# Four mask steps in four slots of the period instead of one block

## What was changed

The step MASK becomes four steps MK0 to MK3, each with one VectorE instruction. In the steady order MK0 stands ahead of H1A and the dispatches D0 to D3, MK1 behind T2 in F6, MK2 behind F7, and MK3 at the start of the next period behind F0 and T1. Each waits for the one selection of the group before that reads its buffer, and each selection waits for its own mask (the semaphore now counts four to a group), with one semaphore increment more between two waits of VectorE. In the order of the first groups, and ahead of the program, the four steps stand together. The lines of VectorE's work are otherwise the same.

```diff
@@ -234,14 +234,14 @@
 
 
         ALL = 1000
-        ORDER = [("F", 0), ("T1", 0), ("LOG", 2), ("EARLY", 3), ("X1", 1), ("MIX", 14), ("NY", 1), ("LOAD", 0), ("EVA", 0),
+        ORDER = [("F", 0), ("T1", 0), ("MK3", 0), ("LOG", 2), ("EARLY", 3), ("X1", 1), ("MIX", 14), ("NY", 1), ("LOAD", 0), ("EVA", 0),
                  ("F", 1), ("LG", 2), ("EV1", 0), ("EV2", 0), ("E0", 0), ("NB", 1), ("MIX", 4),
                  ("F", 2), ("E1", 0), ("EV3", 0), ("RA", 2), ("HX", 2), ("CP0", 0), ("MIX", ALL),
                  ("F", 3), ("CP1", 0), ("E2", 0), ("H2A", 1),
                  ("F", 4), ("E3", 0), ("PREF", 2), ("CP2", 0), ("GT", 2), ("H2B", 1), ("MIX", ALL), ("ADJ", -1),
-                 ("F", 5), ("CP3", 0), ("SLOT", 2), ("MIX", ALL), ("H1A", -1), ("D0", 2), ("D1", 2), ("D2", 2), ("D3", 2),
-                 ("F", 6), ("LIST", 2), ("MIX", 4), ("T2", 1), ("PADS", 2), ("MIX", 8), ("TANH", 0),
-                 ("F", 7), ("H2T", 1), ("OUT", 0), ("LROW", 2), ("NX", -2), ("H1B", -1), ("MASK", -1), ("LISTB", 2),
+                 ("F", 5), ("CP3", 0), ("SLOT", 2), ("MIX", ALL), ("MK0", -1), ("H1A", -1), ("D0", 2), ("D1", 2), ("D2", 2), ("D3", 2),
+                 ("F", 6), ("LIST", 2), ("MIX", 4), ("T2", 1), ("MK1", -1), ("PADS", 2), ("MIX", 8), ("TANH", 0),
+                 ("F", 7), ("H2T", 1), ("OUT", 0), ("LROW", 2), ("NX", -2), ("MK2", -1), ("H1B", -1), ("LISTB", 2),
                  ("MIX", 8)]
 
         FIRST_ORDER = [("EVA", 0), ("WARM", 10), ("T1", 0), ("LOAD", 0), ("EARLY", 3), ("X1", 1), ("MIX", ALL), ("LOG", 2),
@@ -249,10 +249,10 @@
                        ("EV3", 0), ("HX", 2), ("MIX", 2), ("CP1", 0), ("ADJ", -1), ("E2", 0), ("MIX", ALL), ("MIX", ALL),
                        ("H2A", 1), ("RA", 2), ("E3", 0), ("PREF", 2), ("GT", 2), ("CP2", 0), ("MIX", ALL), ("CP3", 0),
                        ("SLOT", 2), ("H2B", 1), ("MIX", 6), ("LIST", 2), ("H1A", -1), ("D0", 2), ("D1", 2), ("D2", 2), ("D3", 2),
-                       ("TANH", 0), ("T2", 1), ("MIX", 8), ("PADS", 2), ("MASK", -1), ("H2T", 1), ("WARM", 10), ("OUT", 0),
+                       ("TANH", 0), ("T2", 1), ("MIX", 8), ("PADS", 2), ("MK0", -1), ("MK1", -1), ("MK2", -1), ("MK3", -1), ("H2T", 1), ("WARM", 10), ("OUT", 0),
                        ("H1B", -1), ("NX", -2), ("MIX", ALL), ("LROW", 2), ("LISTB", 2)]
 
-        AT_START = ("ADJ", "MASK", "H1A", "H1B", "NX", "WARM", "MIX", "F")
+        AT_START = ("ADJ", "MK0", "MK1", "MK2", "MK3", "H1A", "H1B", "NX", "WARM", "MIX", "F")
         LAST_S = (TILES - 1 + DEPTH + TLAG) // (2 * TPG)
 
         def walk(fn, s, first, last, done):
@@ -741,7 +741,7 @@
 
 
                     act.wait_ge(s_adj[b], s * 16 + 16)
-                    wait(act, s_mask, u)
+                    wait(act, s_mask, u * KINDS)
                     nc.scalar.activation(adjb[:, :], adji[b][:, :], ACT.Copy).then_inc(s_adjb, 1)
                 if step == "H2T":
                     wait(act, s_t2, u + 1)
@@ -912,10 +912,12 @@
                 wait(dve, s_e, u * KINDS + k + 1)
                 if k == 0:
                     wait(dve, s_lk, u)
-                    wait(dve, s_mask, u + 1)
+                    wait(dve, s_mask, u * KINDS + 1)
                     v.tensor_tensor(sel, bE[:, 0, :], pen[:, :], ALU.add).then_inc(s_sel, 1)
                 else:
                     wait(dve, s_sel, u * KINDS + k)
+                    apart(dve)
+                    wait(dve, s_mask, u * KINDS + k + 1)
                     apart(dve)
                     v.copy_predicated(sel, mask[:, k - 1, :], bE[:, k % 2, :]).then_inc(s_sel, 1)
                 yield
@@ -1072,13 +1074,14 @@
                     v.tensor_reduce(pfirst[:, :], prun[:, :], X, ALU.add).then_inc(s_padi, 1)
                     dve.wait_ge(s_padi, 4)
                     v.tensor_copy(pslot[:, :], pfirst[:, :]).then_inc(s_padi, 1)
-                if step == "MASK":
+                if step in ("MK0", "MK1", "MK2", "MK3"):
+                    k = int(step[2])
                     wait(dve, s_adjb, u + 1)
-                    wait(dve, s_sel, u * KINDS)
-                    v.tensor_scalar(pen[:, :], adjb[:, :], 1.0, NEG, ALU.not_equal, ALU.mult)
-                    for k in range(1, KINDS):
-                        last = v.tensor_single_scalar(mask[:, k - 1, :], adjb[:, :], float(k + 1), ALU.is_equal)
-                    last.then_inc(s_mask, 1)
+                    wait(dve, s_sel, (u - 1) * KINDS + k + 1)
+                    if k == 0:
+                        v.tensor_scalar(pen[:, :], adjb[:, :], 1.0, NEG, ALU.not_equal, ALU.mult).then_inc(s_mask, 1)
+                    else:
+                        v.tensor_single_scalar(mask[:, k - 1, :], adjb[:, :], float(k + 1), ALU.is_equal).then_inc(s_mask, 1)
                 if step == "SLOT":
                     chains.append(places(s, b))
                 if step == "F":
@@ -1123,7 +1126,8 @@
             in_turn([norm_b(-1, 0)])
             in_turn([statistics(0, 1, 1)])
             in_turn([norm_b(-1, 1), constants()])
-            body("MASK", 0, 0, None)
+            for k in range(KINDS):
+                body(f"MK{k}", 0, 0, None)
             program(dve, body)
```

## The computation

```python
# x: (128, 128, 128) f32, adj: (128, 128, 128) int32 (0 or 1 here; values 1 to 4 select a kind)
def gnn(h, adj, a0, a1, a2, a3, bias):
    e_of = lambda a: leaky(einsum('bid,bjd->bij', h * a[:, 0], h))
    e0, e1, e2, e3 = e_of(a0), e_of(a1), e_of(a2), e_of(a3)
    alpha = where(adj == 1, e0, -max)
    alpha = where(adj == 2, e1, alpha)
    alpha = where(adj == 3, e2, alpha)
    alpha = where(adj == 4, e3, alpha)
    return einsum('bij,bjd->bid', sigmoid(alpha), h) + bias

def ffn(x, gate_w, gate_b, w1, w2, w3):          # 16 experts, hidden 256
    probs = softmax(x @ gate_w + gate_b)
    top_probs, top_idx = top_k(probs, 2)         # renormalised to a sum of 1
    expert_out[e] = (silu(x @ w1[e]) * (x @ w2[e])) @ w3[e]
    return sum over the two chosen experts of gate * expert_out

x = x + gnn(layernorm(x), adj, ...)
x = x + ffn(layernorm(x), ...)
```

## Baseline

| | |
|---|---|
| time, median of 3 runs | 803.4 us (799.18 to 803.89) |
| the profiled execution's own time | 800.01 us |
| its span | 798.2 us |
| TensorE matmul busy | 698.0 us (87%) |
| TensorE weight load busy | 547.2 us (69%) |
| ScalarE busy | 595.5 us (75%) |
| VectorE busy | 586.2 us (73%) |
| GpSimd busy | 538.4 us (67%) |
| mean granted TensorE clock | 0.956 |

### Profiler output for the unedited kernel

How to read it: one execution, slowest core, us unless ns; L and a number is a source line. 1 busy time by engine, 2 the same in 40 slices (tenths; PEclk the granted TensorE clock), 3 DMA queues, 4 the chain that set the end, 5 groups by cost and what they waited for, 6 DMA issues and landing times.

```text
span 798.2 us, 23336 instructions
## 1 busy us (share of the span) xinstructions
PE 698.0 (87%) x4707; PEld 547.2 (69%) x4740; DVE 586.2 (73%) x2815; ACT 595.5 (75%) x1426; POOL 538.4 (67%) x553
## 2 busy tenths in 40 slices
PE   4767799999999999999999999999999987499920
PEld 3666677877777777777777777777777655266610
DVE  6798988888888777787887788887787643066636
ACT  4666688888888888888888888888888655277720
POOL 2045567777777777777777777777777777657630
PEclk9898999999999999999999999999999999799965
DMA  5741333333333333333323333333322222599959
GB/s 142 298 160 64 95 95 105 104 105 105 108 103 103 103 99 102 100 102 98 104 84 100 96 102 100 105 103 104 91 81 79 81 78 81 167 293 329 310 180 357
DMA packets 78751, 104.06 MB, mean 130 GB/s; under 512 B 15856, under 2 KB 52720, under 8 KB 78048
## 3 DMA queue, kind: packets, MB, share of 16 engines
q1 hardware_dynamic: 57072, 59.06, 25.4%
q0 software_dynamic: 17008, 35.90, 12.5%
q10 hardware_dynamic: 4608, 8.39, 2.8%
HBM read 57.97 MB, written 45.32 MB: 129 GB/s over the span
## 4 chain that ended last, share of the span: by engine, by line
PE 43%; issue 18%; POOL 16%; DMA 13%; DVE 6%; SPq 2%; ACT 2%; POOLq 0%; DVEq 0%; ACTq 0%
PE bH L651 15%; POOL dispatched L495 10%; PE bO L662 8%; POOL expert_rows L509 5%; PE bE L545 5%; DMA dispatched<-hx,slot 5%; DMA xg<-dispatched 4%; PE bXH L643 4%; PE bXH L639 3%; PE bE L561 3%; PE bR L581 2%; DMA al_h2T<-expert_rows 2%; SPq L422 1%; DVE sel_lk L920 1%; PE bO L561 1%
## 5 line engine op out<-in xcount | busy, mean ns | idle before, releaser
L509 POOL DMA_INDIRECT expert_rows<-yo,xg x271 | 281.7, 1039 | 98.1 <-issue 77.0
L495 POOL DMA_INDIRECT dispatched<-hx,slot x256 | 249.8, 976 | 130.0 <-issue 84.4
L651 PE MATMUL bH<-w,xh 128*128 x542 | 280.2, 599 | 0.3 <-issue 0.3
L662 PEld LDWEIGHTS bO<-w3s,xh 128*128 128x128 f32 x1084 | 163.5, 192 | 134.6 <-issue 133.1
L1090 DVE TENSOR_TENSOR hid<-sl,bH 128x256 f32<-128x256 f32 x271 | 112.2, 415 | 107.5 <-ACT sl L763 97.0
L662 PE MATMUL bO<-w3s,xh 128*128 x1084 | 166.7, 277 | 2.1 <-ACT yo L767 1.6
L763 ACT ACTIVATE sl<-bH 128x256 f32<-128x256 f32 x271 | 103.6, 382 | 70.0 <-PE bH L651 66.9
L759 ACT ACTIVATE xh<-bXH 128x384 f32<-128x384 f32 (+1 forms) x274 | 132.1, 482 | 27.6 <-PE bXH L643 21.0
L545 PE MATMUL bE<-sc,hT 128*128 128x128 f32 x1024 | 139.1, 282 | 8.5 <-ACT sc L690 4.0
L545 PEld LDWEIGHTS bE<-sc,hT 128*128 128x128 f32 x1024 | 128.4, 198 | 11.6 <-issue 6.1
L767 ACT ACTIVATE yo<-bO,xg 128x128 f32<-128x128 f32 x271 | 99.5, 367 | 28.5 <-DMA expert_rows<-yo,xg 7.8
(11 more groups left out here) (124 smaller groups left out, 827.6 us busy)
## 6 DMA issues: line engine op xcount, KB each, us to landing
xg<-dispatched SPq DMA_DIRECT2D x271, 65.0 KB
xall<-in_x SPq DMA_DIRECT2D x32, 256.0 KB
adji<-in_adj_t SPq DMA_DIRECT2D x32, 256.0 KB
sc<-expert_rows SPq DMA_DIRECT2D x16, 512.0 KB
out_x<-xall ACTq DMA_DIRECT2D x32, 256.0 KB, 5.1
expert_rows<-yo,xg POOLq DMA_INDIRECT x271, 2.2
w<-in_w SPq DMA_DIRECT2D x4, 1024.0 KB, 6.9
dispatched<-hx,slot POOLq DMA_INDIRECT x256, 2.3
```

The source lines that it names most:

```text
L495: nc.gpsimd.indirect_dma_start(out=xs[:, :], out_offset=bass.IndirectOffsetOnAxis(ap=slot[b][:, n:n + 1], axis=0), in_=hx[b][:, n * ROW:(n ...
L509: nc.gpsimd.indirect_dma_start(out=y[:, :], out_offset=bass.IndirectOffsetOnAxis(ap=xg[o % RING][:, D:D + 1].bitcast(U32), axis=0), in_=yo ...
L651: nc.tensor.matmul(bH[h_ % 2][:, :], xh[h_ % 2][:, 0:P], w12[:, bass.ds(e * (2 * HID), 2 * HID)], start=True, stop=True).then_inc(s_hp, 1)
L662: last = nc.tensor.matmul(bO[:, 0:D], xh[(c - 1) % 2][:, (1 + h) * P:(2 + h) * P], w3s[:, bass.ds(e * (2 * D) + h * D, D)], start=(h == 0) ...
```

## Forecast, written ahead of the run

GpSimd's chain of indirect DMAs was taken to bound, TensorE only a little behind. Of about 12 us excess on GpSimd, 0.25 to 0.3 us in each of 23 periods, about 6.5 us off 803.4, gave 797 us, range 789 to 804.

## On the chip

The kernel needs nearly the same time, 0.42% more.

The changed kernel takes 805.1 us (median of 20 runs) against 802.5 us for the kernel before (20 runs): ratio 1.0042, 95% interval 1.0021 to 1.0062. It is slower, by 0.4%, where 797 us was forecast: a small difference, but its interval lies clear of 1. Its profiled execution took 803.75 us, with a span of 802.0 us.

What follows compares the result with a forecast made beforehand.

Steps and rivals of the forecast that it cites:

- The change adds waits and semaphore increments to an engine with slack.: On VectorE, with 20% to spare: no work removed, a four-conversion block (0.41 + 0.68 us) taken apart, additions given no cost.
- The block holds GpSimd off until it ends.: One scatter a period takes 1.47 or 1.48 us, not 0.97; excess 0.54 us a period, about 12 us on GpSimd.
- Split, each conversion can still hold a scatter up, for 0.15 us a period.: On GpSimd, pauses of at most 0.27 to 0.41 us at random phase cost 0.15 us, leaving a 20.5 us period.
- TensorE needs 20.2 us a period and takes part of the gain; 0.25 to 0.3 us are left.: In the steady part, TensorE's 20.2 us plus small gaps limits the gain to 0.25 to 0.3 us in each of 23 periods.
- All four conversions fall on the sensitive moment of a scatter, 815 us.: Rival: phases repeat, so conversions cost 1.2 us instead of 0.54, about 815 us; chance of over 1% slower 0.07.

## Review

### Why the prediction was wrong

The prediction was 797 us; the changed kernel took 805.1 us, 0.42% more than before. The right part was the gain; the missed part was a cost that the sum did not have. In what follows an iteration is one pass of the loop body, two periods; the loop makes nine, and its branch goes back eight times.

**Main cause.** The change adds 58 instructions to VectorE's code ahead of the loop and 12 to its loop body (334 to 346). With that the loop body no longer stays with VectorE from one iteration to the next: VectorE stands idle for 2.9 to 3.1 us at the loop's branch, each of the eight times, while instructions come in by DMA (42 packets of instructions from 220 to 600 us, 4 before). That the place of the code does it is shown. The kernel before, with nothing but 58 idle semaphore increments ahead of its first operation, got a stretch of 3.2 to 3.7 us and took 820.7 us, 2.3% more; with 40 of them it had no stretch and took 807.6 us. The changed kernel with 100 increments ahead lost the stretch: its iteration fell from 42.67 to 41.25 us, and it took 801.5 us although the increments delayed its start by 7 us. That the body must not cross more than one boundary of units of about 256 instructions is worked out from where it began and ended in eight kernels; it fits them all.

**"The change adds waits and semaphore increments to an engine with slack."** The prediction gave these additions no cost, because VectorE was busy for 80% of the time only. This is the step that failed. VectorE's slack does absorb their time: with all the waits, and the code moved clear by 100 increments, an iteration takes 41.25 us; with one wait for all four masks, and so six instructions fewer in the body, 41.22. But they were priced only as time on the engine and not as code in a loop. The idle stretch costs 1.42 us an iteration (42.67 less 41.25), since TensorE runs on for a while and then waits 0.5 to 0.8 us for VectorE's product `hid`, and GpSimd for the slots. Over eight iterations that is about 11 us. It accounts for the miss: the changed kernel moved clear took 801.5 us, less the 7 us of its late start, plus 11, is 805.5.

**"The block holds GpSimd off until it ends."** The prediction had it that four conversions back to back made one indirect DMA of GpSimd 0.5 us longer in each period. Borne out. In the steady part the mean scatter fell from 1035 to 971 ns. With the four steps put together again, and all their waits kept, DMAs of 1.47 to 1.70 us came back at the block. The Trainium skill, page "SBUF — State Buffer", section "SBUF: two separate sides", says that a VectorE operation in a mode that uses both ports locks GpSimd out of the port pair they share, so that it cannot write the descriptors of its DMAs. The traces agree with that for the block: the long DMA spans the fp32 penalty and the three bf16 masks. They do not show it for one conversion alone, as the next step tells. The time of that kernel, 816.2 us, is no measure of the long DMAs: its loop still had the idle stretch, TensorE waited 1.4 to 1.7 us for `hid`, and in seven of eight iterations its granted clock then fell to 0.50 for 3.4 us. The one iteration without the fall took 42.75 us, those of the changed kernel 42.67.

**"Split, each conversion can still hold a scatter up, for 0.15 us a period."** Too high. In the changed kernel a conversion of 0.27 to 0.43 us and an indirect DMA overlapped 72 times between 220 and 600 us, early, in the middle and late in the DMA, and none of those DMAs took more than 1.02 us. The mean of 996 ns in the kernel with one wait for all masks, (996 - 971) x 149 = 3.7 us in 380, is as large as the estimate, 0.2 us a period, but by chance: its one long DMA an iteration (1.31 to 1.34 us) meets another operation of VectorE and no conversion.

**"TensorE needs 20.2 us a period and takes part of the gain; 0.25 to 0.3 us are left."** Right in what is left, wrong in the 20.2. With four slots and one wait for all masks an iteration takes 41.20 us over seven intervals, the kernel before 41.82 over the same seven: 0.31 us a period. In the two kernels shifted by increments without getting the stretch it is 41.25 against 41.81, 0.28 a period. TensorE is busy for 378.0 of 380 us: it bounds at 20.6 us. The matmuls' busy time in the trace before, 97% of the stretch, was too low a measure of what TensorE needs. The kernel with one wait took 794.9 us, ratio 0.9889 (0.9848 to 0.9930): the gain that was forecast is there as soon as the code lies well.

**"All four conversions fall on the sensitive moment of a scatter, 815 us."** This rival had the split conversions cost GpSimd 1.2 us a period and not 0.54; its 815 us is 0.66 us more in 18 periods, and in the 23 in which the gain was counted it would be 819. It was the wrong one. The time did end on the other side, but with GpSimd's DMAs as short as forecast.

What stays open: the exact size of the unit in which code is held (256 instructions, two of them, or 128, three and a little more), why the stretch is 2.7 us in one kernel and 3.7 us in another, and why TensorE waits longer for `hid` where the four conversions stand together. The loop gives 5 to 6 us of the 8.7 by which the medians of the kernel before and of that with one wait differ (803.6 and 794.9 us); where the rest arises was not looked into. The two profiled spans differ by less (798.2 and 794.4 us), but the first is among the shorter of its kernel's 23 (796.0 to 806.3) and the second the longest of six.

### What to carry to other kernels

Count instructions, not only microseconds, when a change adds waits or increments to an engine inside or ahead of a long loop: 58 increments ahead of the loop cost an otherwise unchanged kernel 2.3%. Signs of it are an idle stretch put down to issue at the loop's line, once an iteration at the same instruction, and a jump in the packets of the instruction queue inside the loop. The cure is fewer instructions (one wait for all masks in place of four gave 794.9 us), not more slack. Look at TensorE's granted clock too, before a difference between two kernels with such a stretch is put down to the change between them.

### What the runs showed of the hardware

- A loop body of 334 VectorE instructions was held in full or fetched anew in each iteration depending on where it began: 1001 instructions into VectorE's code an iteration took 41.81 us with 40 packets of instructions in the run, at 1019 it took 44.25 us with 80.
- When the body had to come in again, VectorE stood still for 2.7 to 3.7 us at the branch; where the code was shifted so that, by the same count, a boundary lay a few instructions behind the loop's start, it stood still a second time, for 1.8 us.
- After waits of 1.4 to 2.1 us for `hid`, TensorE's granted clock fell to 0.50 (1.2 GHz) for 3.4 us, in 15 of 16 iterations of the two kernels with the stretch and the block; after waits of 0.5 to 0.8 us it stayed at 1.00. An iteration with the fall took 44.02 us, one without 42.75, in the same kernel.
- Semaphore increments that nobody waits for are not free ahead of the first operation: 64 of them moved it from 3.69 to 7.31 us, 100 to 10.64 us. The last 36 cost 0.09 us each; the first are in part hidden behind the wait for the first load.
- A block of 1.02 us of VectorE conversions made one indirect DMA of GpSimd 0.5 to 0.7 us longer; the same four conversions apart from each other, 0.27 to 0.43 us each, left every DMA that they met in the changed kernel at 0.96 to 1.02 us.
